# Prefix products of a gated scan: from an unrolled, interleaved order to a TensorE loop over rings of three places

## What was changed

The 60 products are now issued by a loop on TensorE, 10 turns of 6 products: three places of two tiles (tiles 0 and 1 for the first 5 turns of the loop, 2 and 3 for the rest), the two tiles alternating strictly. As the loop's code has fixed addresses, its operands lie in rings of three places: VectorE transposes the gates of one place of two tiles at a time into the ring (30 transposes of 512 columns where there were 8 of 1920), GpSimd copies the inputs of the place into the ring ("input") and afterwards the finished prefixes from the ring to where the rest of the stage reads them ("copied"), and ScalarE copies each product out of PSUM into the next place of the ring. Semaphores are counted up by the fillers and down by TensorE. The identity matmul of 128 x 128 becomes four of 32 x 32. All four projections of gates now stand ahead of the first product. The orders of the other engines are written anew, weigh 1 goes from GpSimd to VectorE, and ends become steps of their own. Some semaphores are renamed or shared, which changes nothing else; those hunks are left out here.

```diff
-        RAISED_SLOTS, PADDED_SLOTS, TURNED_SLOTS, PRODUCT_BANKS = 4, 2, 5, 3
+        TURNS, PLACES = N // (2 * T), 3
+        TURN_BLOCKS = 2 * TILE_BLOCKS
+        RAISED_SLOTS, PRODUCT_BANKS = 4, 3
...
+        mcv = carve([("e", RAISED_SLOTS * GROUP * CELL), ("padded", TURNS * LATER * TURN_BLOCKS * WIDE),
+                     ("prefix", N * CELL), ("start", BLOCKS * CELL), ("max", RAISED_SLOTS * GROUP),
...
+        ring_gates = part(old_qkv, 0, PLACES * TURN_BLOCKS * WIDE).rearrange("p (k b c) -> p k b c", k=PLACES, c=WIDE)
+        scan_row = part(old_qkv, PLACES * TURN_BLOCKS * WIDE, BLOCKS * (WIDE + 1)).rearrange("p (b c) -> p b c", b=BLOCKS)
+        ring_factor = part(old_turns, 0, PLACES * TURN_BLOCKS * CELL).rearrange("p (k b c) -> p k b c", k=PLACES, c=CELL)
+        ring_input = part(old_turns, PLACES * TURN_BLOCKS * CELL, PLACES * TURN_BLOCKS).rearrange("p (k b) -> p k b", k=PLACES)
+        scan_end = part(old_turns, PLACES * TURN_BLOCKS * (CELL + 1), BLOCKS * (WIDE + 1)).rearrange("p (b c) -> p b c", b=BLOCKS)
...
+            "pool": "scaled 0, scaled 1, scaled 2, scaled 3, input 0, input 1, input 2, scaled 4, scaled 5, input 3, scaled 6, copied 0, input 4, scaled 7, copied 1, input "
+                "5, copied 2, input 6, copied 3, input 7, copied 4, input 8, copied 5, input 9, copied 6, input 10, copied 7, input 11, copied 8, input 12, copied 9, "
+                "input 13, copied 10, input 14, copied 11, input 15, copied 12, input 16, copied 13, input 17, input 18, copied 14, input 19, copied 15, input 20, "
+                "copied 16, input 21, copied 17, input 22, copied 18, input 23, weigh 0, copied 19, input 24, copied 20, input 25, copied 21, input 26, copied 22, "
+                "input 27, copied 23, input 28, copied 24, input 29, copied 25, copied 26, copied 27, weigh 2",
...
-                def turned(done, g):
-                    done("gates_padded", g)
-                    if g >= TURNED_SLOTS:
-                        done("prefix_product", product_place[(g - TURNED_SLOTS) // 2, LATER])
-                    eng.transpose(g_turned[:, g % TURNED_SLOTS].rearrange("p b t c -> p (b t c)"), g_padded[:, g % PADDED_SLOTS].rearrange("p t c -> p (t c)"))\
-                        .then_inc(signals["gates_turned"], 1)
+                def turned(done, u):
+
+                    turn, q = u // LATER, u % LATER
+                    done("gates_padded", GROUPS_OF_TURN * turn + GROUPS_OF_TURN - 1)
+                    if u >= PLACES:
+                        done("prefix_product", 2 * (u - PLACES) + 1)
+                    eng.transpose(ring_gates[:, u % PLACES].rearrange("p b c -> p (b c)"), g_padded[:, turn, q].rearrange("p b c -> p (b c)"))\
+                        .then_inc(turned_and_input[u % PLACES], 1)
...
                 def masked(done, g):
 
                     done("scaled", g)
-                    done("gates_turned", g - PADDED_SLOTS)
                     later = g_prefix[:, group_blocks(g), 1:BLOCK, 0:SCAN_M]
+                    at = GROUP_BLOCKS * (g % GROUPS_OF_TURN)
                     for e in range(2):
-                        out_ = g_padded[:, g % PADDED_SLOTS, :, SCAN_M * e:SCAN_M * e + SCAN_M].rearrange("p (b t) c -> p b t c", b=GROUP_BLOCKS)
+                        out_ = g_padded[:, g // GROUPS_OF_TURN, :, at:at + GROUP_BLOCKS, SCAN_M * e:SCAN_M * e + SCAN_M].rearrange("p t b c -> p b t c")
                         ins = eng.activation(out_, later, ACT.Copy, scale=parity[:, e:e + 1])
                     ins.then_inc(signals["gates_padded"], 1)
 
-                def kept(done, j, place):
-                    n = product_place[j, place]
+                def first(done, j):
+
+                    done("gates_input", 2 * j + 1)
+                    if j >= 2:
+                        done("prefix_copied", LATER - 4)
+                    eng.activation(ring_factor[:, 0, half_blocks(j % 2)], g_prefix[:, blocks_of(j), 0, :], ACT.Copy).then_inc(factor_ready[0][j % 2], 1)
+
+                def kept(done, n):
+
+                    turn, q, a = n // PRODUCTS_OF_TURN, n % PRODUCTS_OF_TURN // 2, n % 2
                     done("prefix_product", n)
-                    product = product_bank(n)[:, 0:TILE_BLOCKS * CELL].rearrange("p (b c) -> p b c", b=TILE_BLOCKS)
-                    eng.activation(g_prefix[:, blocks_of(j), place, :], product, ACT.Copy).then_inc(signals["prefix_kept"], 1)
-                    if place == LATER:
-                        done("prefix_kept", n)
-                        ends = g_prefix[:, blocks_of(j), LATER, :]
-                        for e in range(2):
-                            eng.activation(scan_end[:, blocks_of(j), SCAN_M * e:SCAN_M * e + SCAN_M], ends[:, :, 0:SCAN_M], ACT.Copy, scale=parity[:, e:e + 1])
-                        eng.activation(scan_end[:, blocks_of(j), WIDE], ends[:, :, SCAN_M], ACT.Copy).then_inc(signals["ends_kept"], 1)
+                    if q == LATER - 1:
+                        eng.activation(g_prefix[:, blocks_of(2 * turn + a), LATER, :], product_bank(n), ACT.Copy).then_inc(signals["last_kept"], 1)
+                        return
+                    k = (q + 1) % PLACES
+                    if q >= PLACES:
+                        done("prefix_copied", (LATER - 1) * turn + q - PLACES)
+                    elif turn:
+
+                        done("prefix_copied", max(c for c in range(LATER - 1) if c % PLACES == q))
+                    eng.activation(ring_factor[:, k, half_blocks(a)], product_bank(n), ACT.Copy).then_inc(factor_ready[k][a], 1)
+
+                def ends(done, j):
+                    done("last_kept", j)
+                    last = g_prefix[:, blocks_of(j), LATER, :]
+                    for e in range(2):
+                        eng.activation(scan_end[:, blocks_of(j), SCAN_M * e:SCAN_M * e + SCAN_M], last[:, :, 0:SCAN_M], ACT.Copy, scale=parity[:, e:e + 1])
+                    eng.activation(scan_end[:, blocks_of(j), WIDE], last[:, :, SCAN_M], ACT.Copy).then_inc(signals["ends_kept"], 1)
...
+                def input_(done, u):
+
+                    turn, q = u // LATER, u % LATER
+                    done("gates_input", GROUPS_OF_TURN * turn + GROUPS_OF_TURN - 1)
+                    if u >= PLACES:
+                        done("prefix_product", 2 * (u - PLACES) + 1)
+                    eng.tensor_copy(ring_input[:, u % PLACES], g_prefix[:, turn_blocks(turn), q + 1, SCAN_M]).then_inc(turned_and_input[u % PLACES], 1)
+
+                def copied(done, c):
+
+                    turn, q = c // (LATER - 1), c % (LATER - 1)
+                    done("prefix_product", PRODUCTS_OF_TURN * turn + 2 * (q + 1) + 1)
+                    eng.tensor_copy(g_prefix[:, turn_blocks(turn), q + 1, :], ring_factor[:, (q + 1) % PLACES]).then_inc(signals["prefix_copied"], 1)
...
             def tensor(self, eng, run, base):
-                def gates(done, j):
-
-                    done("gates_less", 2 * j - 1)
+                eng.wait_ge(slot_free, base + SLOTS)
+                done = self.waits(eng)
+                for j in range(TILES):
+
+                    done("less", 2 * j - 1)
                     tokens = feedT[:, 0, T * j:T * j + T]
                     for c in range(CELL + 1):
                         ins = eng.matmul(all_logits[:, c], gwa[:, ROWS * c:ROWS * c + ROWS] if c < CELL else gwv[:, :], tokens, start=True, stop=True)
                     ins.then_inc(signals["projected"], 1)
 
-                def product(done, j, place):
-
-
-                    n = product_place[j, place]
-                    if place == 1:
-                        done("gates_turned", 2 * j + 1)
-                        done("gates_input", 2 * j + 1)
-                    else:
-                        done("prefix_kept", product_place[j, place - 1])
-                    done("prefix_kept", n - PRODUCT_BANKS)
-                    bank_ = product_bank(n)[:, 0:TILE_BLOCKS * CELL].rearrange("p (b c) -> p b c", b=TILE_BLOCKS)
-                    quarters = [slice(WIDE * r, WIDE * r + WIDE) for r in range(4)]
-                    eng.matmul(bank_[:, :, SCAN_M], eye, g_prefix[:, blocks_of(j), place, SCAN_M], start=True, stop=True)
-                    for b in range(TILE_BLOCKS):
-                        g, at = 2 * j + b // GROUP_BLOCKS, b % GROUP_BLOCKS
-                        for rows in quarters:
-                            ins = eng.matmul(bank_[rows, b], g_turned[rows, g % TURNED_SLOTS, at, place - 1], g_prefix[rows, TILE_BLOCKS * j + b, place - 1],
-                                             start=False, stop=True, skip_group_check=True)
-                    ins.then_inc(signals["prefix_product"], 1)
-
-                def mix(done, j):
+                quarters = [slice(WIDE * r, WIDE * r + WIDE) for r in range(4)]
+
+                with eng.Fori(0, TURNS * (LATER // PLACES)):
+                    for k in range(PLACES):
+                        for a in range(2):
```

(122 more changed lines are left out.)

17 lines of the change are left out of this document (6 added, 11 removed), and 23 rows, old and new, of the table SCAN_ORDER.

## What the kernel has to compute

```python
    def _L1_attn_b_ref(x, norm_w, W_v, W_a, W_out):
        ...
        D = 128
        M = 16
        H = D // M
        ...
        h = _rmsnorm(x, norm_w)
        v = (h @ W_v.T).reshape(B, T, H, M)
        gate_logits = (h @ W_a.T).reshape(B, T, H, M, M + 1)
        gates = jax.nn.softmax(gate_logits, axis=-1)
        a0 = gates[..., 0]
        A = gates[..., 1:]
        A_t = jnp.moveaxis(A, 1, 0)
        u_t = jnp.moveaxis(a0 * v, 1, 0)

        def step(state, inp):
            At, ut = inp
            new = jnp.einsum('bhij,bhj->bhi', At, state) + ut
            return (new, new)
        init = jnp.zeros((B, H, M), dtype=x.dtype)
        _, ys = jax.lax.scan(step, init, (A_t, u_t))
        h_out = jnp.moveaxis(ys, 0, 1).reshape(B, T, D)
        return x + h_out @ W_out.T
    ...
    x = L0_attn_a_x
    x = x + _L0_attn_a_ref(_layernorm(x, axis=-1), ...)
    x = x + _L0_ffn_ref(_layernorm(x, axis=-1), ...)
    x = x + _L0_attn_b_ref(_layernorm(x, axis=-1), ...)
    x = x + _L0_ffn_ref(_layernorm(x, axis=-1), ...)
    x = x + _L1_attn_a_ref(_layernorm(x, axis=-1), ...)
    x = x + _L1_ffn_ref(_layernorm(x, axis=-1), ...)
    x = x + _L1_attn_b_ref(_layernorm(x, axis=-1), ...)
    x = x + _L1_ffn_ref(_layernorm(x, axis=-1), ...)
    return x
```

## The kernel as it stood

| what | value |
|---|---|
| time, median of 3 runs | 804.5 us (801.71 to 835.05) |
| profiled execution, its own time | 800.88 us |
| its span on the slowest core (core 4) | 799.1 us |
| TensorE matmul busy, whole span | 562.3 us (70%) |
| VectorE / ScalarE / GpSimd busy | 542.1 / 311.3 / 181.3 us |
| chain that ended last, by engine | PE 43%, DVE 39%, issue 8%, ACT 7% |
| chain, lines of the scan's products | L1738 8%, L1734 4% of the span |
| first and last start of L1738 | 616.2 and 737.9 us |
| granted TensorE clock, 616 to 640 us / 640 to 738 us | 0.76 / 0.50 of full speed |
| HBM traffic, 640 to 738 us | 28 packets, 0.44 MB, of it the instruction queue q8 26 packets, 0.43 MB |

### Its profile

How to read it: one execution, slowest core, us unless ns; L and a number is a source line. 1 busy time by engine, 2 the same in 40 slices (tenths; PEclk the granted TensorE clock), 3 DMA queues, 4 the chain that set the end, 5 groups by cost and what they waited for, 6 DMA issues and landing times.

```text
span 799.1 us, 18297 instructions; the slowest of 8 cores (791.6 to 799.1 us)
## 1 busy us (share of the span) xinstructions
PE 562.3 (70%) x7464; PEld 430.0 (54%) x7476; DVE 542.1 (68%) x1487; ACT 311.3 (39%) x835; POOL 181.3 (23%) x190
## 2 busy tenths in 40 slices
PE   3899856776687566786668489956446788888164
PEld 2799823572367233573357246743346777777043
DVE  4897569985986439965986657758848813412787
ACT  2232245644655024744564357643014433212130
POOL 3473342204320125213330100010004220221100
PEclk9899867798879658899899869986567755555565
DMA  7540000000000000000000000000000000000000
GB/s 191 152 114 1 1 1 0 1 2 0 1 2 1 0 0 1 1 2 0 1 3 1 0 1 2 2 1 0 0 1 1 3 4 5 5 5 4 1 0 14
DMA packets 12602, 10.50 MB, mean 13 GB/s; under 512 B 6519, under 2 KB 11238, under 8 KB 12390
## 3 DMA queue, kind: packets, MB, share of 16 engines
q1 hardware_dynamic: 12518, 9.33, 4.3%
HBM read 9.06 MB, written 0.26 MB: 12 GB/s over the span
## 4 chain that ended last, share of the span: by engine, by line
PE 43%; DVE 39%; issue 8%; ACT 7%; POOL 1%; DMA 1%; SPq 0%; DVEq 0%; POOLq 0%; ACTq 0%
PE P L1738 8%; PE P L474 5%; PE P L1734 4%; ACT arena L744 3%; PE P L1719 3%; DVE arena L1435 3%; PE P L1326 3%; PE P L1339 3%; DVE bound L1438 3%; PE P L883 3%; DVE small L609 2%; DVE arena L604 2%; DVE arena L630 2%; DVE small L640 2%; DVE arena L603 2%
## 5 line engine op out<-in xcount | busy, mean ns | idle before, releaser
L1738 PE MATMUL P<-arena 32*32 32x17 f32 x3840 | 67.5, 208 | 15.1 <-issue 15.1
L1738 PEld LDWEIGHTS P<-arena 32*32 32x32 f32 x3840 | 58.4, 144 | 19.2 <-issue 17.5
L474 PE MATMUL P<-arena 128*128 128x128 f32 (+1 forms) x448 | 53.5, 277 | 5.0 <-issue 3.1
L474 PEld LDWEIGHTS P<-arena 128*128 128x128 f32 x448 | 51.7, 192 | 6.8 <-issue 4.7
L231 POOL TENSOR_TENSOR small<-small,minus_half 128x4 f32<-128x4 f32 x11 | 11.1, 1009 | 186.3 <-DVE small L942 178.1
L1682 ACT ACTIVATE arena<-P 128x136 f32<-128x136 f32 x60 | 17.3, 289 | 88.7 <-PE P L1738 88.7
L744 ACT ACTIVATE arena<-P,small 128x128 f32<-128x128 f32 x128 | 45.0, 382 | 5.4 <-DVE small L640 5.2
L1046 PE MATMUL P<-masks,arena 128*128 128x128 f32 x40 | 10.2, 404 | 39.8 <-DVE arena L948 16.0
L1734 PE MATMUL P<-arena,masks 128*128 128x8 f32 x120 | 33.6, 353 | 6.2 <-ACT arena L1682 4.8
L460 POOL TENSOR_TENSOR arena<-arena,masks 128x512 f32<-128x512 f32 x24 | 31.6, 1325 | 27.8 <-PE P L474 21.2
L1256 ACT ACTIVATE arena<-P,small 128x128 f32<-128x128 f32 (+3 forms) x64 | 30.2, 525 | 17.2 <-DVE small L1183 17.1
(11 more groups left out here) (321 smaller groups left out, 1560.1 us busy)
## 6 DMA issues: line engine op xcount, KB each, us to landing
wqkv<-in_L_ffn_wqkv SPq DMA_DIRECT2D x1, 1536.0 KB
gwa<-in_gates_a SPq DMA_DIRECT2D x1, 1088.0 KB, 5.7
turnt<-in_rope SPq DMA_DIRECT2D x2, 512.0 KB, 6.8
masks<-in_masks SPq DMA_DIRECT2D x1, 960.0 KB, 6.9
w<-in_L_ffn_w SPq DMA_DIRECT2D x1, 682.0 KB
wwo<-in_L_ffn_wo SPq DMA_DIRECT2D x1, 512.0 KB
fw<-in_routed_w SPq DMA_DIRECT2D x1, 320.0 KB
x<-in_x SPq DMA_DIRECT2D x1, 256.0 KB, 2.9
```

The costliest lines, as they stand in the source:

```text
L474: ins = eng.matmul(out_[:, n * h:n * h + n], lhs[:, 128 * h:128 * h + 128], rhs[:, n * h:n * h + n], start=True, stop=True)
L1738: ins = eng.matmul(bank_[rows, b], g_turned[rows, g % TURNED_SLOTS, at, place - 1], g_prefix[rows, TILE_BLOCKS * j + b, place - 1], start= ...
```

## On the chip

New time over old: 0.961, so faster.

The changed kernel takes 773.9 us (median of 5 runs, 769.7 to 786.9) against 803.4 us of the kernel before (median of 5): the ratio is 0.961, with a 95% interval of 0.956 to 0.965. The ratio leaves out two slow runs, the 786.9 us of the changed kernel, in which two cores showed a granted clock of 0.71 and 0.72 against 0.77 to 0.78 on the rest, and an 835.1 us of the kernel before. The profiled execution has a span of 768.8 us on its slowest core (core 6), where before it was 799.1 us.

The account below looks back on a forecast made before the run. TensorE was taken as the bound: loop start 628 us, plus 72 of products and 10 of stalls, ends the products at 710 instead of 738. With the tail, 804.5 - 25 gives 779; predicted 780 us, 8 in 10 between 765 and 825.

Parts of the forecast that it names:

- The way that was named: TensorE's products: they end at 710 us, 28 us before 738, although the loop begins at 628 us rather than 616.
- a fixed price of 0.7 us a block: TensorE's products: some 0.7 us of gap beside each block of instructions, about every 3.8 us; the loop removes these issue gaps.
- the identity as a saving of its own: Identity matmul of each product: eight small records (0.12 us) in place of two large save 0.4 us a product.
- The product: TensorE's loop: 1.2 us a product instead of 2.03 us, 72 us for 60.
- Start and stalls: TensorE's loop begins after the fourth projection of gates, at 628 us rather than 616; 10 us of stalls for the rings' fillers.
- The tail: Behind the products, the last 16 block steps, weigh and sums: about 13 us as before, perhaps 3 us more.
- The way to the other side: Loop body of some 870 instructions fetched anew each turn: 10 turns 145 us, about 840 us; slower by over 2%: 0.22.

## Looking back

### Why the prediction was right, and where its steps were off

**The outcome.** 780 us were forecast, with 765 to 825 us as the range, and 773.9 us were measured (ratio 0.961, 0.956 to 0.965). The way that was named, products that end much earlier against a later start, is the one that the trace shows.

**The main cause.** In the kernel before, TensorE's products were bound by the pace at which straight code reached it, one block of 256 instructions in 3.6 to 3.8 us, and the loop took that bound away. The same kernel with its loop written out took 824.1 us instead of 773.9, and the products' extent went from 69.4 to 121.4 us. Wherever the code was fetched the pace is one and the same, whatever a product does:

| kernel | matmul and weight records | extent of the products, median core, us | ns a record |
|---|---|---|---|
| before, wide identity | 7,920 | 118.2, less 6.1 of a projection between | 14.2 |
| before, small identities | 8,640 | 127.6, less 6.1 | 14.1 |
| changed, loop written out | 8,640 | 121.4 | 14.1 |
| changed, body of 30 products | 8,640 | 123.2 | 14.3 |
| changed, loop, wide identity | 7,920 | 93.1 | 11.8 |
| changed, body of 12 products | 8,640 | 72.2 | 8.4 |
| changed | 8,640 | 69.4 | 8.0 |

The extents are from the first to the last gate matmul's start; the 6.1 us are the projection of the last tile's gates, which the old order has among the products. The first four rows are straight code or a body that does not stay, at 14.1 to 14.3 ns a record; the last three are bound by TensorE's own work and by waits, with 12 products in the body also by its first turn, which was fetched. The figures are means over the extent; within it, 640 to 738 us on the slowest core of the kernel before, 6,602 records in 98 us are 14.8 ns each. The clock is not what differs: from 660 to 700 us the granted clock was 0.50, the 1.2 GHz level, on every core of all seven kernels.

**The step that failed: the gaps were taken as a fixed price of 0.7 us a block, and the identity as a saving of its own.** The prediction split the 2.03 us of a product into 0.98 us of gate matmuls, 0.53 us of identity and a remainder, mostly gaps beside each fetched block of code, and took 0.4 us off for the identity besides the gaps. But the gaps were what was left of a period of 3.6 to 3.8 us for each 256 instructions. Work taken off TensorE widens them. (Of the remainder, 31 us in all, 16.6 us were such gaps, 6.1 us the projection among the products and 4.8 us waits for ScalarE.) The kernel before with only the small identities shows it: 144 records a product instead of 132, idle time for "issue" ahead of the products 53.1 us instead of 16.6, 811.5 us, 1.2% slower. The sum came out although this step was wrong, because loop and identity were changed together: with the loop, the wide identity kept, the kernel took 794.1 us (ratio 0.991), and the small ones gave another 20 us.

**The product was mis-sized.** 1.2 us was forecast and 0.96 us measured: the 72 records follow each other at 13.3 ns, the identity's among them, and no gap was left, so 60 products are 57.6 us instead of 72. This term alone is 14 us too large. Its 15.4 ns a record had been read from products with the wide identity, where the 64 gate records take 0.98 us until the next identity begins; this is so in the loop with the wide identity too, a product of which takes 1.50 us.

**Start and stalls held.** The loop begins behind the fourth projection of gates. The first product was forecast for 628 us and began at 630.0 on the slowest core, and 10 us of stalls were forecast. The extent of 69.4 us is 11.8 us more than 57.6, mostly 9.7 us of waits for ScalarE and the nine jumps within it at 0.28 us each. Part of these waits are not of the start: while GpSimd weighed tile 0 (4.49 us), VectorE's weighing of tile 1 took 5.30 us instead of 2.43, and GpSimd's next copy into the prefixes took 2.61 us instead of 0.42 behind it; TensorE stood still for 3.0 us. The timeline of 680 to 688 us has (L1607 is the weighing, L1753 the copy):

```profile
680.12 4.49 POOL L1607 TENSOR_TENSOR arena<-arena 128x2176 f32<-128x2176 f32 x1 [0.84 <-DVE arena L1659]
...
681.60 5.30 DVE L1607 TENSOR_TENSOR arena<-arena 128x2176 f32<-128x2176 f32 x1
...
684.56 2.61 POOL L1753 COPY arena<-turnt 128x272 f32<-128x272 f32 x1
```

**The tail was mis-sized the other way.** For the part behind the products (block steps, weighing, sums, projection) 13 us as before and perhaps 3 more were forecast; from the last product's end to the last projection it is 20.8 us, against 12.6. The two tiles of the second half now end together, so 15 block steps stand behind the products, where before it was 7. And one of the steps took 4.33 us instead of 0.20, since GpSimd's multiplication of 4.43 us had begun 0.15 us ahead of it; with that moved to VectorE all steps took 0.2 us and the tail was 18.9 us. The two errors, 14 us too much in the products and 5 us too little in the tail, point opposite ways and in part cancel: that the forecast lies only 6 us above the measured time is to that extent luck.

**The way to the other side was real, for a longer body.** A body fetched anew in each turn was named as the way to about 840 us, at 3.8 us for 256 instructions. With a body of 6 products (some 870 instructions) no block came between 640 and 700 us, once the first turn was fetched; with 30 (some 4,330) blocks came every 3.6 us and the kernel took 824.4 us, as with straight code. With 12 (some 1,750) it took 773.8 us. The Trainium skill, page "Runtime: NRT & Kernel Launch", section "Instruction fetch mechanics", gives TensorE's instruction memory 128 KiB, 2,048 instructions, refilled in blocks of 16 KiB. The traces agree in the block (26 packets, 0.43 MB), and the three lengths of body agree with a limit of that size, though no length between 1,750 and 4,330 was run. By the same section crossing a block's border is mostly hidden; here it is not, at about 2 us of idle time in every 3.6 to 4.0 us of the changed kernel with its loop written out, and the measurement decides.

### What to carry to other kernels

When "issue" idle comes in a regular rhythm and instruction packets come in the same rhythm, divide the time by the instructions, not by the gaps: if the quotient stays (here 3.6 to 3.8 us for 256 instructions, 14 to 15 ns each), the code's arrival is the bound, and making the matmuls cheaper gives nothing, or costs time if it takes more instructions. Then repeat code instead of writing it out, with a body that stays with the sequencer (870 and 1,750 instructions did, 4,330 did not), and only after that make the work itself smaller, which is then worth most of its price (here 0.4 of 0.54 us a product). Count what the loop's regular order moves behind it: here a later start and a tail 8 us longer.

### What the runs showed of the hardware beyond what was expected

- The jump back to a body of 870 instructions that stays cost 0.28 us, and no block of code was fetched for it.
- Straight code for TensorE with many small matmuls came at one 16 KiB block in 3.6 to 3.8 us (4 to 5 GB/s on the page). On every core of the four kernels with such code the products took the time of this pace, and it did not change with what the instructions do. Why a block takes that long stays open.
- A VectorE operation of 33 columns with two inputs in SBUF took 4.33 us while GpSimd ran a tensor_tensor of 2,176 columns for 4.43 us, and 0.20 us otherwise. The Trainium skill, page "SBUF — State Buffer", section "Who interferes with whom", says that a VectorE instruction with two SBUF inputs contends with a GpSimd instruction that reads SBUF, and that the order of issue decides which of them is blocked. The trace agrees: GpSimd began 0.15 us earlier, and the step ended with it.
